# The last four operations of a block's end, moved from VectorE to POOL in a graph attention layer

### What does this kernel compute?

```python
h = maximum(layernorm(x), 0)                      # x: 8192 x 64
Wh = h @ W                                        # 64 x 64
e = (Wh @ a_src)[:, None] + (Wh @ a_dst)[None, :]
e = where(e > 0, e, 0.2 * e)
attention = softmax(where(adj > 0, e, -9e15), axis=1)   # adj: 8192 x 8192, int32
out = x + elu(attention @ Wh)
```

### What does the change do?

POOL makes the block's end from the mean on: the product of mean and no-edge flags, its sum with `num`, max(num, 0) - 1, the sum with the residual, and the sum with Exp. VectorE's four operations (two of them of three operands) become five on POOL. POOL waits for `end_half`'s last operation of both halves; what ScalarE waits for keeps its name.

```diff
@@ -228,6 +228,8 @@
                 eng.wait_ge(first_rows, 2)
             else:
                 eng.wait_ge(rows_in[n], b * 8 + 8 * n)
+
+        LINKS = 14
 
         def within(half):
             return not isinstance(half, int) or half < 2 * NB * NC
@@ -369,6 +371,27 @@
                         pool.wait_ge(stored, b * 16)
                     held()
                     pool.dma_start(res, x_t[:, bass.ds(b * RT, RT), :]).then_inc(res_in, 16)
+
+
+                    pool.wait_ge(end_c, b * LINKS + LINKS)
+                    held()
+                    nc.gpsimd.tensor_tensor(spare, mean_wh[:, :].unsqueeze(1).to_broadcast([P, RT, F]),
+                                            no_edge[:, :, :].rearrange("p h t -> p (h t)").unsqueeze(2)
+                                            .to_broadcast([P, RT, F]), ALU.mult).then_inc(pool_end, 1)
+                    pool.wait_ge(pool_end, b * 3 + 1)
+                    held()
+                    nc.gpsimd.tensor_tensor(num, num, spare, ALU.add).then_inc(num_ready, 1)
+                    pool.wait_ge(num_ready, b + 1)
+                    held()
+                    nc.gpsimd.tensor_scalar(spare, num, 0.0, -1.0, ALU.max, ALU.add).then_inc(pool_end, 1)
+                    pool.wait_ge(pool_end, b * 3 + 2)
+                    pool.wait_ge(res_in, b * 16 + 16)
+                    held()
+                    nc.gpsimd.tensor_tensor(res, res, spare, ALU.add).then_inc(pool_end, 1)
+                    pool.wait_ge(pool_end, b * 3 + 3)
+                    pool.wait_ge(elu_out, b + 1)
+                    held()
+                    nc.gpsimd.tensor_tensor(num, elu, res, ALU.add).then_inc(res_done, 1)
                     pool.wait_ge(res_done, b + 1)
                     held()
                     pool.dma_start(out_t[:, bass.ds(b * RT, RT), :], num).then_inc(stored, 16)
@@ -709,7 +732,6 @@
                                                        ALU.bitwise_and, ALU.bitwise_xor)\
                             .then_inc(pos_ready, 1)
 
-                LINKS = 15
 
                 def copy_sums(b, h):
                     v.wait_ge(granule_done, b * GR + (GR - 1 + h))
@@ -739,37 +761,16 @@
                     tie(nc.vector.tensor_tensor(num[:, bass.ts(h, HT), :], ends[:, :, 0, :], ends[:, :, 1, :],
                                                 ALU.add), 7)
 
-                def end_mean(b):
-
-                    wait(v, mean_in, 1)
-                    edges = no_edge[:, :, :].rearrange("p h t -> p (h t)")
-                    nc.vector.tensor_tensor(spare, mean_wh[:, :].unsqueeze(1).to_broadcast([P, RT, F]),
-                                            over_f(edges), ALU.mult).then_inc(end_c, 1)
-                    v.wait_ge(end_c, b * LINKS + LINKS)
-                    nc.vector.tensor_tensor(num, num, spare, ALU.add).then_inc(num_ready, 1)
-
-                def end_out(b):
-                    v.wait_ge(num_ready, b + 1)
-                    nc.vector.scalar_tensor_tensor(res, num, 0.0, res, ALU.max, ALU.add).then_inc(dve_end, 1)
-                    v.wait_ge(dve_end, b + 1)
-                    v.wait_ge(elu_out, b + 1)
-                    nc.vector.scalar_tensor_tensor(num, elu, -1.0, res, ALU.add, ALU.add)\
-                        .then_inc(res_done, 1)
-
                 def supertile(b, c, n, first=False):
                     ended = None if first else b - 1
                     compare(b, c, n, sums_of=ended if c == 0 else None)
                     if first:
                         low_features(c)
-                    if c == 1 and ended is not None:
-                        end_mean(ended)
                     unpack(b, c)
                     mask(b, c, 0)
                     if c == 0 and ended is not None:
                         end_half(ended, 0)
                         copy_sums(ended, 1)
-                    if c == 2 and ended is not None:
-                        end_out(ended)
                     if first and c + 1 < XG:
                         scale_features(c + 1)
                     mask(b, c, 1)
@@ -808,8 +809,6 @@
                 end_half(NB - 1, 0)
                 copy_sums(NB - 1, 1)
                 end_half(NB - 1, 1)
-                end_mean(NB - 1)
-                end_out(NB - 1)
             with v.If(fast == 0):
                 v.wait_ge(g_rows, 16)
                 v.sem_inc(g_score, 1)
```

More of the change, by code:

```diff
@@ L186, in gat_preln_program @@
         round_pe, round_read = sem("round_pe"), sem("round_read")
-        end_c, dve_end = sem("end_c"), sem("dve_end")
+        end_c, pool_end = sem("end_c"), sem("pool_end")
         num_ready, elu_act, elu_out = sem("num_ready"), sem("elu_act"), sem("elu_out")
```

### What does the profiler show before the change?

One profiled execution on the slowest core, in us unless ns is written; L12 is line 12 of the kernel. 1 busy time (PEld: TensorE's weight loads), 2 busy tenths in 40 slices (PEclk: granted clock), 3 DMA queues, 4 the chain that ended last, 5 costly groups with the idle time before them and its releaser, 6 DMA issues. The chain is left out here.

```text
span 883.4 us, 15856 instructions
## 1 busy us (share of the span) xinstructions
PE 752.4 (85%) x5892; PEld 349.6 (40%) x5892; DVE 727.0 (82%) x1276; ACT 682.2 (77%) x434; POOL 37.6 (4%) x56
## 2 busy tenths in 40 slices
PE   3658995989999799797999899978999889998994
PEld 3513332443445344343444334433444434353443
DVE  5897998779985997939987898849988799969963
ACT  3889996786997799756998689955998779977701
POOL 2100000000100002000100000000000002000000
PEclk9979999998999999898999999989999999999997
DMA  9989998977999799956999879958899789996000
GB/s 270 419 317 362 378 372 303 342 289 275 384 420 342 283 362 410 404 203 230 382 411 364 324 286 392 415 236 301 300 406 418 297 317 387 414 359 245 26 1 14
DMA packets 45904, 279.60 MB, mean 316 GB/s; under 512 B 11008, under 2 KB 11136, under 8 KB 13056
## 3 DMA queue, kind: packets, MB, share of 16 engines
q1 hardware_dynamic: 43392, 270.57, 79.0%
q0 software_dynamic: 2288, 7.87, 2.5%
q10 hardware_dynamic: 144, 0.07, 0.0%
HBM read 276.33 MB, written 2.16 MB: 315 GB/s over the span
## 5 line engine op out<-in xcount | busy, mean ns | idle before, releaser
L941 PE MATMUL bank<-masks,feat 128*128 128x512 fp8e4 x2048 | 480.9, 390 | 35.1 <-DVE masks L701 33.6
L399 ACT ACTIVATE signs<-ring,sc 128x4096 fp8e4<-128x4096 int32 x128 | 473.8, 3702 | 0.0
L941 PEld LDWEIGHTS bank<-masks,feat 128*128 128x128 f16 x2048 | 194.5, 100 | 315.2 <-issue 112.9
L674 DVE TENSOR_SCALAR below<-rows,neg_d 128x1024 uint8<-128x1024 f32 x416 | 280.4, 749 | 11.0 <-issue 7.3
L701 DVE SCALAR_TENSOR_TENSOR masks<-nibbles,below 128x512 int32<-128x512 int32 x256 | 159.6, 684 | 23.5 <-PE bank L950 15.8
L707 DVE SCALAR_TENSOR_TENSOR masks<-nibbles,masks 128x512 int32<-128x512 int32 x256 | 159.2, 682 | 0.0
L406 ACT ACTIVATE packs<-bank,sc 128x512 uint16<-128x512 f32 x64 | 43.9, 686 | 131.4 <-PE bank L866 131.4
L866 PE MATMUL bank<-signs,weigh 128*32 128x512 fp8e4 x1024 | 79.4, 387 | 55.7 <-ACT signs L399 34.7
L950 PE MATMUL bank<-masks,den_w 128*2 128x512 fp8e4 x2048 | 125.2, 386 | 0.0
L465 ACT ACTIVATE below<-rows,sd 128x1024 int8<-128x1024 f32 x96 | 106.2, 1141 | 8.6 <-DMA rows<-sd_rows 8.6
L950 PEld LDWEIGHTS bank<-masks,den_w 128*2 128x2 f16 x2048 | 52.0, 85 | 55.9 <-issue 4.7
(11 more groups left out here) (117 smaller groups left out, 261.7 us busy)
## 6 DMA issues: line engine op xcount, KB each, us to landing
ring<-in_adj SPq DMA_DIRECT2D x128, 2048.0 KB, 10.6
rows<-sd_rows POOLq DMA_DIRECT2D x7, 512.0 KB, 11.8
feat<-in_x SPq DMA_DIRECT2D x4, 512.0 KB, 5.3
big<-in_x POOLq DMA_DIRECT2D x8, 256.0 KB, 8.7
out_x<-big POOLq DMA_DIRECT2D x8, 256.0 KB, 8.2
sd_rows<-sdT ACTq DMA_DIRECT2D x1, 64.0 KB, 7.4
w<-in_L_gnn_W SPq DMA_DIRECT2D x2, 16.0 KB, 3.0
a<-in_L_gnn_a SPq DMA_DIRECT2D x2, 0.2 KB, 2.3
```

Of the source, the lines that this page charges most:

```text
L399: nc.scalar.activation(signs_p[:, s % 2], slots[:, s], ACT.Sign, bias=minus_half, saturate=False).then_inc(signed, 1)
L674: ins = nc.vector.tensor_scalar(below8[:, below0(c) + t, :], s_rows[:, n], neg_d[:, j:j + 1], 120.0, ALU.is_le, ALU.mult)
L941: nc.tensor.matmul(acc[k][h][:, :], feats[:, k, tile_of(c, t), :], masks8[:, h, k, t, :], start=(c == 0 and t == 0), stop=(c == NC - 1 and ...
```

### How long did it take before?

| | |
|---|---|
| median of three runs | 883.0 us |
| the profiled execution, time and span | 885.1 us, 883.4 us |
| granted TensorE clock, mean | 0.956 |
| TensorE busy | 752.4 us (85%) |
| VectorE busy | 727.0 us (82%) |
| ScalarE busy | 682.2 us (77%) |
| POOL busy | 37.6 us (4%) |
| matmuls of the sums, idle before them | 35.1 us, of it 33.6 us until VectorE's masks |
| `end_half`'s first operation, idle before it | 77.5 us, until TensorE's merge |

### What did the forecast say?

TensorE was taken as the limit outside block ends, and its wait for VectorE just after one. The terms 883 + 16 + 1.5 were stated as about 899 us; 898 us was predicted, range 873 to 908.

### Did it help?

Change in run time: +3.3%.

The changed kernel takes 910.6 us (median of four runs, 908.98 to 911.82) against 882.1 us before: 1.033 times the time, 95% interval 1.027 to 1.039, or 28.5 us slower. The profiled execution has a span of 907.3 us against 883.4 us, and a mean granted TensorE clock of 0.939 against 0.956.

The account below looks back on a forecast made before the run.

Parts of the forecast that it names:

- Taking VectorE's two mean operations out of the way gives 1.4 us at each of seven block ends.: Ahead of the second supertile's masks: removing the mean operations takes about 1.4 us off the path per block end, 10 us altogether.
- The last two operations give nothing.: In the third supertile of a block: removing VectorE's last two operations gains nothing, since TensorE still has work then.
- POOL's four operations take 3.7 us, and cost VectorE about their full length.: In the 8.70 us comparison run after a block end: four POOL operations, 0.95 us each, delay VectorE by about 3.7 us.
- So the masks come 2.3 us later, 16 us in seven blocks.: At the seven block ends: 3.7 us lost less 1.4 us gained makes masks 2.3 us later each, +16 us.
- ScalarE's Relu and Exp will not wait.: After a block end: Relu and Exp start 29 us after POOL may begin, so they do not wait for it.
- Nothing else follows at a block's end.: At the seven block ends: the sum holds only the later masks' 16 us, with no further term there.
- The kernel's end grows by 1.5 us.: After the last block: three POOL operations and one after Exp, replacing VectorE's at 0.7 us, add about 1.5 us.
- The sum.: Whole kernel: 883 + 16 + 1.5, stated as about 899 us, with 898 us predicted.

### Why the kernel became slower, and where the prediction fell short

The main cause: at six of the seven inner block ends four POOL operations, 6.4 us in all (6.9 us at one), run beside thirteen comparisons of VectorE that stand ahead of the masks TensorE waits for, and stretch them from 8.7 to 12.2 or 12.3 us. TensorE's seven waits for masks grew by 15.1 us, and the matmuls behind them, at a lower clock, by 7.8 us. With the same POOL operations cut to 8 elements each, and every wait kept, the comparisons took 8.74 us and the kernel 863.4 us instead of 910.6 us. With POOL operations of the same shapes added on a scratch tile to the kernel before, and nothing moved, it took 908.6 us instead of 883.5 us. The direction that was forecast was right, but 898 us with a range of 873 to 908 us was too low.

- *Taking VectorE's two mean operations out of the way gives 1.4 us at each of seven block ends.* Right, as far as it goes: with POOL's work cut to 8 elements each of the seven waits was 1.1 to 1.3 us shorter.
- *The last two operations give nothing.* Right: TensorE does not wait for masks in the third supertile.
- *POOL's four operations take 3.7 us, and cost VectorE about their full length.* Both halves were off, and by luck they cancelled. Beside the comparisons they took 1.04, 1.49, 2.49 and 1.41 us, 6.4 us, and VectorE lost 3.6 us, 0.56 of that. The operation of maximum and add was the worst guess: 0.95 us was the estimate, and it takes 1.92 us with nothing beside it.
- *So the masks come 2.3 us later, 16 us in seven blocks.* Right in size, for the reason just given: 5.93 us of wait instead of 3.65 us, and 15.1 us over the seven.
- *ScalarE's Relu and Exp will not wait.* Right: they waited for POOL only at the kernel's end, once.
- *Nothing else follows at a block's end.* This is the step that failed: the sum went from the masks' delay straight to the time and left the clock out. The sixteen matmuls after each wait took 3.61 us at full clock in two of seven cases before, in none after, and up to 6.54 us; that is 7.8 us over the seven ends, between one profiled execution of each kernel. The mean granted clock agrees in direction: 0.939 in all four executions of the changed kernel, 0.956 to 0.960 in seven of the kernel before. The row that shows it was there beforehand: 5.30 us for these sixteen, where others took 3.63 us. In the kernel whose POOL operations were cut to 8 elements, with a shorter wait, they ran at full clock in six of seven cases.
- *The kernel's end grows by 1.5 us.* Mis-sized: 4.2 us in the trace, and 3.5 us came back when the last block's end alone was made by VectorE again. Five POOL operations stand there in a row at 1.04 to 1.92 us, where the prediction had four at 0.95 us each.
- *The sum.* Its terms, 883 + 16 + 1.5, give 900.5 us, and not the 899 or 898 us that were stated; and four operations at 0.95 us are 3.8 us and not 3.7 us. Added up rightly the forecast would still have been 10 us too low.

The sum with measured terms is 15.1 us of waits, 7.8 us of clock and 4.2 us at the end, 27.1 us; 28.5 us were measured between the medians. The spans of the two profiled executions differ by 23.9 us, as the changed kernel also came to its first block end 2.8 us earlier. That stretch took 183.1 to 186.0 us in the six kernels that were profiled, and no run here shows why.

The Trainium skill ("SBUF — State Buffer", "Who interferes with whom") has VectorE's two-port operations and POOL's operations exclude each other for whole instructions, and lets issue order decide who waits. The traces agree that single instructions are held: of thirteen comparisons the median took 0.74 us and the longest 1.75 us. The loser was not always the same: right after a block's end POOL got in between the comparisons, and some mask operations, which have two inputs, were stretched by it too (four took 3.57 us instead of 2.50 us), but with POOL released only after the first masks eight of them kept their time and one POOL operation of 1.04 us stood for 5.53 us. Why it had to wait there, no run here shows.

The first inner block end is the exception. There POOL's first operation started 10 us after `end_half`, at 193.7 us, past the comparisons (8.70 us), and met the masks instead, four of which took 4.83 us; the wait was 4.66 us. The profile has a MODIFY_POOL_CONFIG of POOL's sequencer at 183.7 us and nothing of POOL's from there to 193.7 us; with POOL released only after the first masks the same 10 us stand between 199.2 and 209.2 us.

### What carries over to other kernels?

An almost empty row in the profile does not make POOL a free engine: before work is moved there, look for what VectorE does in the same microseconds, and whether another engine waits for that. Price each POOL operation by its own kind, and price a longer wait of TensorE with the clock of the matmuls behind it, which the same rows show. With POOL's operations cut to 8 elements, which leave the comparisons alone but also most of the result uncomputed, the kernel took 863.4 us against 883.5 us: 20 us, about twice the 10 us that were taken off the path. That is the most that this change could hope for here; no kernel here that does all the work was faster than the one before.

### What did the runs show of the hardware?

- Who waits is not settled by the kind of operation alone. Thirteen comparisons of one input gave way to a series of four POOL operations of full size (8.70 us became 11.84 to 13.44 us), but in the kernel whose POOL operations were cut to 8 elements the last of them, released in the midst of later comparisons, stood 1.60 us instead of 0.21 us while they kept to 8.71 us. Of the mask operations of two inputs, four took 3.57 us and once 4.83 us instead of 2.50 us beside POOL, but eight in a row, the first of them started 0.27 us ahead of POOL's first operation, kept to 4.9 us while that operation stood for 5.53 us.
- With VectorE idle beside it, a POOL operation of maximum and add on 512 columns takes 1.92 us, an add of two tiles 1.26 us, a product of two broadcast inputs 1.04 us.
- A longer wait went with a lower clock here, but does not settle it alone: after a wait of 2.3 to 2.5 us sixteen matmuls took 3.61 us in six of ten cases and 5.3 us in four, after 3.65 us from 3.61 to 6.28 us, after 5.9 to 6.8 us never less than 5.70 us.
